# Forward transform in fp32 from the loaded tiles, with rearranged passage and mixing

## The diff under test

The forward transform keeps x1 as it was loaded: no fp16 parts are made, and the wave matmuls read the fp32 tile and the fp32 waves, 16 matmuls a group in place of 48. All scaling moves to ACT's copy of the modes. There are 8 tile buffers in place of 4, and a buffer is loaded again when PE has read it. The waves are loaded first, and the first two groups go over the height while the norms are made. In the passage the last sample loads nothing ahead, and the first half of the turned weights is stored as soon as it is made. In mixing the matmul of 128 x 128 columns becomes two of 64 x 64, which leaves out the products of unlike rows.

```diff
@@ passage, SyncE
-                    sp.wait_ge(stat_read, s * 8 + 8)
-                    sp.sem_inc(passed, 1)
-                    for g, buf, done in ((1, "A", 9), (2, "B", 10)):
-                        sp.wait_ge(x1_ready, n0 + (3 * done + 1) + 1)
-                        store_out(buf, s, 6 * done - 4)
-                        load_x(buf, nxt, 6 * g, 6)
-                        load_res(buf, nxt, 6 * g - 4)
-                        load_stat(buf, nxt2, g - 1)
-                    sp.wait_ge(turned, s * 8 + 9)
...
+                sp.wait_ge(stat_read, s * 8 + 8)
+                sp.sem_inc(passed, 1)
+                store_turned(0, s * 8 + 5)
+                for g, buf, done in ((1, "A", 9), (2, "B", 10)):
+                    sp.wait_ge(x1_ready, n0 + (3 * done + 1) + 1)
+                    store_out(buf, s, 6 * done - 4)
+                    if last:
+                        continue
+                    load_x(buf, nxt, 6 * g, 6)
+                    load_res(buf, nxt, 6 * g - 4)
+                    load_stat(buf, nxt2, g - 1)
+                store_turned(1, s * 8 + 9)
@@ forward, tiles and loads
-        xt = [sb(f"xt{i}", [P, 4, 2 * IMG]) for i in range(NX)]
-        xh = [sb(f"xh{i}", [P, 4, 2 * IMG], f16) for i in range(NX)]
-        xl = [sb(f"xl{i}", [P, 4, 2 * IMG], f16) for i in range(NX)]
+        xt = [sb(f"xt{i}", [P, 4, 2 * IMG]) for i in range(G)]
...
-            sp.dma_start(cst[:], spec).then_inc(here, 16)
-            sp.dma_start(mv[:], stats_d).then_inc(here, 16)
+            sp.dma_start(cst[:, 0:OFF_BACK], spec[:, 0:OFF_BACK]).then_inc(waves_here, 16)
...
+            load(0, 0)
+            sp.dma_start(cst[:, OFF_GROUP:NSPEC], spec[:, OFF_GROUP:NSPEC]).then_inc(here, 16)
+            sp.dma_start(mv[:], stats_d).then_inc(here, 16)
+            for g in range(1, G):
+                load(0, g)
...
-                for g in range(8):
-                    sp.wait_ge(lo_ready, 2 * n + (2 * (8 + g - NX) + 2))
+                for g in range(G):
+                    sp.wait_ge(y_ps, n + (g + 1))
                     load(s, g)
@@ forward, TensorE
-                pe.wait_ge(lo_ready, n * 2 + 2)
+                pe.wait_ge(x_here[g], use)
...
-                            nc.tensor.matmul(dst, xh[xb][:, c, cols], wave[:, 0, a], start=(a == 0), stop=False)
-                            nc.tensor.matmul(dst, xh[xb][:, c, cols], wave[:, 1, a], start=False, stop=False)
-                            last = nc.tensor.matmul(dst, xl[xb][:, c, cols], wave[:, 0, a], start=False, stop=(a == 1))
+                            last = nc.tensor.matmul(dst, xt[g][:, c, cols], along[:, a], start=(a == 0), stop=(a == 1))
...
+            pe.wait_ge(waves_here, 16)
+            over_h(0, 0, 16)
+            moments()
+            over_h(1, 1, 16)
+            spread_out()
+            over_w(0, 0)
+            for g in range(1, G):
+                over_h((g + 1) % G, g + 1, 16 if g + 1 < G else 32)
+                over_w(g, g)
@@ mixing
-        bank = [ps(f"bank{i}", [P, XQ, T * C]) for i in range(2)]
+        bank = [ps(f"bank{i}", [P, XQ, 2 * C]) for i in range(2)]
...
-                    last = nc.tensor.matmul(bank[n % 2][:, x, :].rearrange("p (t o) -> p t o", t=T),
-                                            ft[:, kx].rearrange("p t g b -> p (t g b)"), wt[k % 2][:, :, kx * C:(kx + 1) * C],
-                                            start=True, stop=True)
+                    for j in range(2):
+                        rows = slice(2 * j, 2 * j + 2)
+                        last = nc.tensor.matmul(bank[n % 2][64 * j:64 * j + 64, x, :].rearrange("p (t o) -> p t o", t=2),
+                                                ft[:, kx, rows].rearrange("p t g b -> p (t g b)"), wt[k % 2][:, rows, kx * C:(kx + 1) * C],
+                                                start=True, stop=True)
```

More of the change, by code:

```diff
@@ L230, in _ @@
             load_first(0, 1 % S)
[L231 to L235, removed]
-                    for j in range(ROWS):
[L237 to L268, removed]
-                    sp.wait_ge(stat_read, s * 8 + 8)
-                    sp.sem_inc(passed, 1)
-                    for g, buf, done in ((1, "A", 9), (2, "B", 10)):
-                        sp.wait_ge(x1_ready, n0 + (3 * done + 1) + 1)
-                        store_out(buf, s, 6 * done - 4)
-                        load_x(buf, nxt, 6 * g, 6)
-                        load_res(buf, nxt, 6 * g - 4)
-                        load_stat(buf, nxt2, g - 1)
-                    sp.wait_ge(turned, s * 8 + 9)
[L279 to L287, removed]
@@ new lines, in sample, with store_turned @@
+            def sample(s, half, last):
+                snap = (lambda v: v) if last else sp.snap
+                nxt = snap((s + 1) % S)
+                n0 = snap(s * NCH)
+                sp.wait_ge(turned, s * 8 + 1)
+                for j in range(ROWS):
+                    y = snap((s * -ROWS + (3 * M // 2 - j)) % (M // 2) + M // 2) if half else s * ROWS + j
+                    sp.dma_start(w_rows[j * C:(j + 1) * C, :, 0:M], mode_w[:, :, bass.ds(y, 1), :].rearrange("i o a x -> i o (a x)")
+                                 ).then_inc(rows_here, 16)
+                with sp.Fori(0, 3) as i:
+                    ni = snap(n0 + i * 6)
+                    for k, buf in ((0, "A"), (1, "B")):
+                        g = 1 + k
+                        sp.wait_ge(x1_ready, ni + (3 * g + 1) + 1)
+                        store_out(buf, s, i * 12 + (6 * g - 4))
+                        sp.wait_ge(lo_ready[0], ni + (3 * g + 3) + 1)
+                        load_x(buf, s, i * 12 + 6 * (g + 2), 6)
+                        load_res(buf, s, i * 12 + (6 * (g + 2) - 4))
+                        sp.wait_ge(stat_read, s * 8 + i * 2 + (k + 1))
+                        load_stat(buf, nxt, i * 2 + (g + 1))
+                for g, buf in ((7, "A"), (8, "B")):
+                    sp.wait_ge(x1_ready, n0 + (3 * g + 1) + 1)
+                    store_out(buf, s, 6 * g - 4)
+                    sp.wait_ge(lo_ready[0], n0 + (3 * g + 3) + 1)
+                    load_x(buf, s, 6 * (g + 2), 6 if g == 7 else 4)
+                    load_res(buf, s, 6 * (g + 2) - 4)
+                    if g == 7:
+                        for q in range(Q):
+                            b, n = edge(q)[0]
+                            sp.dma_start(shifted(x1s, s, q, b, n), out["C"][q * C:(q + 1) * C, b:b + n, :]).then_inc(stored["C"], 16)
+                        for q in range(Q):
+                            b, n = edge(q)[1]
+                            sp.dma_start(res["D"][q * C:(q + 1) * C, b:b + n, :], shifted(xs, s, q, 62 + b, n)).then_inc(res_here["D"], 16)
+                        load_c(nxt)
+                nxt2 = snap((s + 2) % S)
+                r0 = snap(s * ROWS - half * (M // 2)) if half else s * ROWS
+                def store_turned(i, made):
+                    sp.wait_ge(turned, made)
+                    at = half if i == 0 else 1 - half
+                    for j in range(ROWS):
+                        sp.dma_start(turned_d[bass.ds(r0 + j, 1), i, at].rearrange("a i x -> (a i) x"),
+                                     w_cols[i][j * C:(j + 1) * C].rearrange("p x o -> p (x o)")).then_inc(turned_out, 16)
+                sp.wait_ge(stat_read, s * 8 + 8)
[10 more added lines that the diff above has]
+                store_turned(1, s * 8 + 9)
+                sp.wait_ge(x1_ready, n0 + NCH + 1)
+                for q in range(Q):
+                    b, n = edge(q)[1]
+                    sp.dma_start(shifted(x1s, s, q, 62 + b, n), out["D"][q * C:(q + 1) * C, b:b + n, :]).then_inc(stored["D"], 16)
@@ L288, in _ @@
+            with sp.Fori(0, S // 2) as s:
+                sample(s, 0, False)
+            with sp.Fori(S // 2, S - 1) as s:
+                sample(s, 1, False)
+            sample(S - 1, 1, True)
             sp.wait_ge(bn1_aggr, S)
@@ L293, in _ @@
                 if k != "D":
-                    sp.wait_ge(x_here[k], 64 * (n * S + 1))
-                sp.wait_ge(res_here[k], 64 * (n * S + (k != "D")))
+                    sp.wait_ge(x_here[k], 64 * (n * S + (k == "C")))
+                sp.wait_ge(res_here[k], 64 * (n * S + (k == "C")))
                 if k in "AB":
-                    sp.wait_ge(st_here[k], 16 * (4 * S + 1))
+                    sp.wait_ge(st_here[k], 16 * 4 * S)
             sp.wait_ge(stored_stats, 16)
@@ L878, in build_forward @@
 def build_forward(nc, x1d, stats_d, spec, f_d, fm_d, turned_d, wt, S):
-    f32, f16 = mybir.dt.float32, mybir.dt.float16
+    f32 = mybir.dt.float32
     ALU, ACT = mybir.AluOpType, mybir.ActivationFunctionType
-    NX, NS = 4, 2
+    G, NS = C // 4, 2
     with ExitStack() as ctx:
-        sb = lambda n, s, d=f32: ctx.enter_context(nc.sbuf_tensor("f_" + n, s, d))
+        sb = lambda n, s: ctx.enter_context(nc.sbuf_tensor("f_" + n, s, f32))
         ps = lambda n, s: ctx.enter_context(nc.psum_tensor("f_" + n, s, f32))
```

(219 more changed lines are left out.)

## The program it belongs to

```
gn(v)  = (v - mean) / sqrt(var + 1e-5)         per sample, 16 groups of 2 channels
layer 0: x = x + conv3(conv2(conv1(gn(x))))    3x3 kernels, mixed per sample from 4 experts
layer 1: X  = real(fft2(gn(x))) - imag(fft2(gn(x)))
         Xc = the 64 x 64 middle modes of X;  Xr = X flipped periodically
         total = einsum(bixy,ioxy->boxy)((Xc+Xrc)/2, weight) + the same of ((Xc-Xrc)/2, flipped weight)
         out = inverse of total, padded to 256 x 256;  x = x + out + bias
```

## Baseline

| | |
|---|---|
| median of 3 runs | 4530.73 us (4526.63 to 4530.75) |
| profiled execution | 4530.56 us, span 4528.8 us |
| PE busy | 4284.4 us, 95% |
| PE weight loads busy | 2679.8 us, 59% |
| DVE / ACT busy | 2781.8 us, 61% / 3287.1 us, 73% |
| POOL busy | 1743.7 us, 39% |
| DMA | 1092.21 MB, mean 241 GB/s |
| granted clock of PE, mean | 0.986 |

### Profiler output for the unedited kernel

The page is one execution under the profiler, slowest core; times in us unless marked ns, Lnnn a source line. Parts: engine busy times, 40 slices in busy tenths (PEclk is TensorE's granted clock), DMA queues, the critical chain, the costliest instruction groups (busy, mean ns, idle before and its releaser), DMA issues. The chain is left out here.

```text
span 4528.8 us, 120975 instructions
## 1 busy us (share of the span) xinstructions
PE 4284.4 (95%) x40114; PEld 2679.8 (59%) x40114; DVE 2781.8 (61%) x4477; ACT 3287.1 (73%) x6227; POOL 1743.7 (39%) x2000
## 2 busy tenths in 40 slices
PE   6999999999999999999999999999588878999998
PEld 3555555555555555555555555555477777888887
DVE  5655555555565555655556555555699965665555
ACT  4888888888888888888888888888588875333333
POOL 4455464555646555464555645555100000000000
PEclk9999999999999999999999999999899998999999
DMA  7877878778877877887778777878899978999999
GB/s 176 199 185 179 196 186 193 186 184 194 194 186 187 197 181 184 194 192 187 186 184 194 189 189 187 198 181 190 303 350 343 341 289 336 403 406 408 402 410 377
DMA packets 676836, 1092.21 MB, mean 241 GB/s; under 512 B 117521, under 2 KB 548401, under 8 KB 616561
## 3 DMA queue, kind: packets, MB, share of 16 engines
q1 hardware_dynamic: 675952, 1090.82, 83.7%
q10 hardware_dynamic: 768, 0.26, 0.0%
HBM read 763.44 MB, written 327.43 MB: 241 GB/s over the span
## 5 line engine op out<-in xcount | busy, mean ns | idle before, releaser
L373 PE MATMUL bank<-ring_B,w_now 128*64 128x512 f16 (+1 forms) x14139 | 3066.5, 377 | 24.7 <-ACT ring_B L313 12.3
L373 PE MATMUL bank<-ring_A,w_now 128*64 128x512 f16 (+1 forms) x14139 | 3067.1, 377 | 0.0
L373 PEld LDWEIGHTS bank<-ring_B,w_now 128*64 128x64 f16 x14139 | 1522.8, 109 | 1467.4 <-issue 34.2
L373 PEld LDWEIGHTS bank<-ring_A,w_now 128*64 128x64 f16 x14139 | 1522.7, 109 | 13.9
L604 DVE SCALAR_TENSOR_TENSOR ring_A<-bank,ring_A 128x512 f16<-128x512 f32 (+1 forms) x1027 | 696.0, 678 | 1117.6 <-ACT ring_A L445 1101.8
L311 ACT COPY ring_B<-ring_A 64x516 f32<-64x516 f32 x1590 | 988.1, 621 | 504.7 <-DVE ring_A L604 443.2
L313 ACT COPY ring_B<-ring_A 64x516 f32<-64x516 f32 x1059 | 658.5, 622 | 12.3
L758 POOL TENSOR_TENSOR ring_A<-xn,ring_A 128x512 f16<-128x512 f32 x515 | 582.7, 1131 | 94.9 <-POOL xn L756 93.4
L445 ACT ACTIVATE ring_A<-bank 128x512 f16<-128x512 f32 (+1 forms) x1027 | 597.9, 582 | 15.5 <-PE bank L373 12.4
L1484 DVE SCALAR_TENSOR_TENSOR i_ot<-i_ob,i_bias_bc,i_xt 128x512 f32<-128x512 f32 x512 | 365.4, 747 | 289.2 <-DMA i_xt<-x 165.2
L1429 PE MATMUL i_ob<-i_back,i_u 128*128 128x256 f32 x2048 | 529.3, 381 | 9.3 <-ACT i_u L1455 7.0
(11 more groups left out here) (170 smaller groups left out, 4495.6 us busy)
## 6 DMA issues: line engine op xcount, KB each, us to landing
f_xt<-x SPq DMA_DIRECT2D x128, 1024.0 KB, 7.2
i_xt<-x SPq DMA_DIRECT2D x128, 1024.0 KB, 15.9
out<-i_ot SPq DMA_DIRECT2D x128, 1024.0 KB, 14.1
st_in_A<-in_x SPq DMA_DIRECT2D x65, 1024.0 KB, 7.5
st_in_B<-in_x SPq DMA_DIRECT2D x65, 1024.0 KB, 7.7
x_in_A<-in_x SPq DMA_DIRECT2D x324, 192.0 KB, 3.9
res_A<-in_x SPq DMA_DIRECT2D x324, 192.0 KB, 5.2
res_B<-in_x SPq DMA_DIRECT2D x324, 192.0 KB, 4.9
```

Of the source, the lines that this page charges most:

```text
L373: last = nc.tensor.matmul(dst[64 * half:64 * half + 64, 0:nb * IMG], w_now[n][:, w, 64 * dx:64 * dx + 64], r[side][:, kind, s0:s0 + nb, dx ...
```

## On the chip

The kernel now needs 2.3% more time.

The kernel became slower: 4632.07 us (4632.04 to 4634.13, four runs) against 4528.94 us before (4526.63 to 4530.75, four runs), a ratio of 1.023 with a 95% interval of 1.0214 to 1.0246. The profiled span grew from 4528.8 to 4630.3 us, by 101.5 us.

The account below looks back on a forecast made before the run. PE, held by fp32 weight loads, was to bound the forward transform while DVE, ACT and DMA wait. 4531 + 120 (forward transform) - 15 (passage 5, mixing 10) gave about 4635 us, 8 times in 10 between 4580 and 4670.

Parts of the forecast that it names:

- The step that carried the sum: Forward transform: each fp32 wave record costs its 128-column weight load, 0.111 us; 40 records make 4.44 us a group, 128 groups 568.
- The rival: Forward transform: fp32 load hides behind the stream, 0.055 us a record, transfers bound the stage, kernel about 4460 us; faster 0.17.
- The length of the old stage: Old forward transform: 3222.7 to 3665.2 us, first wave matmul to last mode matmul, 442 us for 128 groups, 3.46 each.
- The small terms of the stage: New forward transform, beyond its groups: the 16 middles add about 7 us, the still cool clock about 8.
- The start itself: New forward transform: wave matmuls start before the norm chain, at about 3202 us.
- The passage: Shorter last passage, before the forward transform: should save about 5 us.
- Mixing: Mixing stage: four half-wide loads replace two full ones, loading time stays the same; given 10 us less.

## Review

### Why the prediction was right, and where a step was not

**The main cause: the weight load.** The change replaced 48 fp16 wave matmuls of a group by 16 in fp32, which run as 32 records, each behind a weight load of 128 fp32 columns. A record takes 0.112 us, because that load takes so long; the 65 columns that it streams are hidden behind it. With the 8 records over the width a group takes 4.46 us of PE alone, where the old stage took about 3.5 us a group with PE, DVE, ACT and DMA nearly level (and of PE alone some 2.4 us: 48 records 0.031 us apart and about 0.9 us for the modes). That is the outcome: putting the old forward transform back alone brought 4632.1 us down to 4512.7 us, 119.4 us. That it is the load and not the arithmetic was shown from both sides. Loading 64 columns in place of 128, at the same 65 streamed, gave 0.063 us a record and 4470.6 us; streaming 128 columns behind the same load left 0.112 us a record and 4628.6 us.

**The step that carried the sum held.** The prediction read the load from the kernel before: 109 ns for 32 fp32 columns and 199 ns for 128, so some 0.9 ns a column on top of a fixed latency, and eight back-to-back records 0.11 us apart. That spacing alone could have been the stream's, since those records stream 130 columns; the two durations at two widths told load from stream. It forecast 0.111 us a record and 4.44 us a group, against 0.112 and 4.46 measured. "TensorE: Matmul & The Clock Gate" of the Trainium skill, in its section on LDWEIGHTS, counts a load by its columns alone, at columns / 1.2 ns, by which 128 columns are estimated at 107 ns; the trace agrees to 5% for fp32 (0.112 us a record). The same page's section on weight-path perf modes says that the fast weight load leaves fp32 out; the trace agrees, as the fp16 wave matmuls with their 128 columns of weights followed each other every 0.031 us and those of fp32 every 0.112. Timeline of the kernel before, three wave matmuls in a row:

```profile
3439.93 0.20 PE L1003 MATMUL f_b<-f_wave,f_xh 128*128 128x65 f16 x1
...
3439.97 0.19 PE L1004 MATMUL f_b<-f_wave,f_xh 128*128 128x65 f16 x1
...
3440.00 0.19 PE L1005 MATMUL f_b<-f_wave,f_xl 128*128 128x65 f16 x1
```

**The rival fell.** The way to a faster kernel was that the fp32 load hides behind the stream, at 0.055 us a record and 4460 us. The records took twice that. The kernel that cut the load in half, at 0.063 us a record, took 4470.6 us, near the price of 4460. It does not confirm the reason given for that price, that the transfers alone would set it: PE was busy for 350 of 360 us there.

**The length of the old stage was misread.** The prediction took 3665.2 us for the end of the last mode matmul of the kernel before, but the modes of three more groups follow, as 24 records; the last one ends at 3669.64 + 2.25 = 3671.9. Timeline of the kernel before:

```profile
3667.17 1.16 PE L1014 MATMUL f_b<-f_cst,f_y 128*128 128x130 f32 x8 [0.49 <-DVE f_y L1119]
...
3669.64 2.25 PE L1014 MATMUL f_b<-f_cst,f_y 128*128 128x130 f32 x16
```

From its first wave matmul the stage ran for 449 us and not 442. The passage is a term of its own in the sum, so the change of this stage has to be counted from its first DMA. From there the old one ended after 475.2 us and not 468.5. The new one was forecast to end after 588 us (3785 - 3196.7) and ended after 600.9 (3785.4 - 3184.5). That makes 126 us more where 120 were forecast: both lengths were too short, and half of the error fell away in the difference. That the new end, forecast near 3785, was measured at 3785.4 is luck: the stage began 12 us earlier and lasted 12.6 us longer than assumed.

**The small terms of the stage were too small.** From its first wave matmul to its last mode matmul the new stage was to take 583 us: 568 for the groups, 7 for the middles (a matmul of 32 weight columns for the last mode, once a sample) and 8 for the cool clock. It took 595.3. The 128 groups of 4.46 us make 571. A group with a middle takes 5.23 us against 4.47 (wave loads at 3747.50 and 3752.73), 0.76 more, and the fifteen that lie before the last mode matmul make 11 us. The other 13 us go at the start: the granted clock was 0.50 (1.2 GHz) in the first 20 us and 1.00 in the rest, and the first two blocks of 32 loads took 6.90 and 6.95 us, against 3.65 in the steady part, after PE had sat idle for 13.66 us. The start itself was foreseen well: the first wave matmul was expected 5.3 us after the stage's first DMA and came 5.6 us after it, against 26 us before.

**The passage was undersized.** It was given 5 us and brought 12.2 in the profile, and 8 to 10 in the profiles of the experiments, which share the new passage. Which of its two changes brought it was not tried.

**Mixing: the size was about right, the reason was not.** The prediction said that four half-wide loads in place of two full ones keep the loading time the same. They don't: in the new kernel 64 such records take 2.08 us, 0.0325 each, so the four of a column take 0.13 us where the two full ones took 0.23, with half the columns to load and half to stream in each. PE was busy for 124.5 us of 155 in mixing before and for 79.5 of 144 after. The 45 us less of PE work gained only 7.5 us of the 10 forecast, because the stage's transfers and the copies behind the matmuls take over: timeline of the kernel after, mixing, where PE waits for ACT before each of these blocks.

```profile
3818.17 2.14 ACT L1274 ACTIVATE m_ft<-m_f_raw,m_half_is 128x1024 f32<-128x1024 f32 x1
...
3818.29 2.08 PE L1234 MATMUL m_bank<-m_wt,m_ft 128*64 128x64 f32 x64 [1.29 <-ACT m_to L1258]
...
3820.34 1.17 ACT L1258 COPY m_to<-m_bank 32x512 f32<-32x512 f32 x2
...
3821.65 2.08 PE L1234 MATMUL m_bank<-m_wt,m_ft 128*64 128x64 f32 x64 [1.27 <-ACT m_to L1258]
```

ACT's scaling of 2.14 us and its two copies, 1.17 us together, make 3.3 us, the distance of the two PE rows, and PE works 2.08 of it. Later in the stage PE waits for the mode weights instead (18.3 us in six waits).

**The sum.** Forecast: +120 - 5 - 10 = +105 us. Measured in the spans: +125.7 for the forward transform from DMA to DMA, -12.2 passage, -7.5 mixing, -4.5 inverse transform, together +101.5. The forecast of 4635 us came within 3 us of 4632.1 partly by luck: a forward transform 6 us worse than forecast and a passage 7 us better offset each other. The 4.5 us of the inverse transform, whose code didn't change, stay unexplained. It took 692.8 and 691.3 us in the two kernels whose wave matmuls load 128 fp32 columns, and 696.5 to 698.2 us in the other four.

### What to carry to other kernels

A small fp32 matmul costs its weight load and not its columns when it streams about as many columns as it loads or fewer: here 0.112 us for each of its two records at 128 columns of weights, whether 65 or 128 were streamed. Dropping high and low parts in fp16 removed two thirds of the matmuls and most of the forward transform's work of two engines, and still lost 119 us, because the engine that stayed got the slower instruction; before such a trade, multiply records by their spacing for the engine that is left. And where the output can be cut into two halves of the partitions, two half-wide matmuls side by side do the same fp32 work in little more than half the time: this alone turned 4632.1 us into 4469.3.

### What was new of the hardware

- Two fp32 matmuls of 64 weight columns into different halves of the partitions overlap in their loads as well as in their streams. 64 such records took 2.02 us, and 32 of a single half took 2.02 us too, while 32 of full width took 3.57. Inside a block the loads start 0.029 us apart ((1.95 - 0.138) / 63), 0.058 for a single half and 0.112 at full width. "TensorEngine Tiling (Array Packing)" of the Trainium skill, in its section on when to use tiling, offers twofold column tiling for a left operand of 64 columns; the trace agrees: 1.9 times inside a block (0.112 over twice 0.029), about 1.8 times over the whole block (3.57 over 2.02).
- Going between half-wide and full-wide matmuls costs something both ways. In both kernels with half-wide wave matmuls the eight full-wide ones that follow took 1.09 us until the next wave load, and 0.89 us where all are full-wide: 0.20 us. From the last half-wide load to the first full-wide one 0.21 us passed (2.02 - 31 x 0.058 for a single half), 0.15 more than the spacing. The same waits for semaphores stand in the code where all are full-wide, and neither gap shows there. From these rows it is an estimated 0.35 us in each of 128 groups, about 45 us in all. Why was not tried.
- An fp32 load of 128 columns on 8 partitions lasts 190 ns and one of 8 columns on 128 partitions 87 ns in the kernel before: one of 128 columns on 128 partitions lasts 190 ns as well, in the inverse transform. Columns count, partitions don't. Lines by form of the kernel before, weight loads:

```profile
L1429 PEld LDWEIGHTS i_ob<-i_back,i_u 128*128 128x128 f32 x2048 | 387.8, 190 | 70.3 <-ACT i_u L1455 13.5 <-issue 4.4
...
L358 PEld LDWEIGHTS prep_ps<-wc2t,hbs 8*128 8x128 f32 x34 | 5.2, 190 | 7.5 <-issue 6.6 <-DVE hbs L570 0.9
L354 PEld LDWEIGHTS prep_ps<-gapb,wc1t 128*8 128x8 f32 x34 | 1.6, 87 | 10.6 <-POOL gapb L719 7.3 <-issue 3.3
```
